# Softmax denominators from one joined total, in an attention kernel whose totals are built by accumulating transfers

**Profiler page.** How to read it: one execution, slowest core, us unless ns; L and a number is a source line. 1 busy time by engine, 2 the same in 40 slices (tenths; PEclk the granted TensorE clock), 3 DMA queues, 4 the chain that set the end, 5 groups by cost and what they waited for, 6 DMA issues and landing times. The chain is left out here.

```text
span 3182.2 us, 39186 instructions
## 1 busy us (share of the span) xinstructions
PE 3043.2 (96%) x14960; PEld 2034.7 (64%) x14960; DVE 2044.8 (64%) x2815; ACT 1403.7 (44%) x2505; POOL 1610.8 (51%) x528
## 2 busy tenths in 40 slices
PE   7989999999999999999999994899999989999999
PEld 5768655555555555555555532688888867888887
DVE  4647888888888888898888833733333365333333
ACT  3222566667666666666666662411111133111111
POOL 2000588888898888888888883221211122211110
PEclk9999999999999999999999997999999999999999
DMA  5483588888888888888887665010010121010001
GB/s 193 172 239 142 133 165 173 169 176 171 168 175 165 173 173 169 172 168 172 177 166 162 144 126 182 3 58 20 20 37 35 42 103 40 20 39 21 20 0 53
DMA packets 123370, 376.98 MB, mean 118 GB/s; under 512 B 11584, under 2 KB 28864, under 8 KB 96464
## 3 DMA queue, kind: packets, MB, share of 16 engines
q0 software_dynamic: 27648, 201.34, 31.6%
q1 hardware_dynamic: 95568, 173.57, 18.9%
HBM read 114.53 MB, written 58.72 MB: 54 GB/s over the span
## 5 line engine op out<-in xcount | busy, mean ns | idle before, releaser
L538 DVE TENSOR_REDUCE p_part<-p_smax 128x1 f32<-128x512 f32 x2048 | 1249.1, 680 | 118.7 <-PE p_smax L679 114.8
L442 ACT ACTIVATE p_prob<-p_sT 128x512 f32<-128x512 f32 x2048 | 1060.0, 603 | 482.0 <-PE p_sT L668 452.7
L218 POOL TENSOR_TENSOR p_pair_sum<-p_prob 128x2048 f32<-128x2048 f32 x192 | 900.5, 4690 | 75.6 <-ACT p_prob L442 41.8
L679 PE MATMUL p_smax<-p_kbuf,p_qbuf 96*128 96x512 f32 x2048 | 756.4, 411 | 9.4 <-DMA p_qbuf<-p_rows 7.5
L668 PE MATMUL p_sT<-p_qbuf,p_kbuf 97*128 97x512 f32 x2048 | 746.2, 405 | 12.6 <-ACT p_prob L442 11.5
L1141 PE MATMUL p_bank<-p_h,p_w_part 128*128 128x512 f32 x3072 | 720.1, 390 | 0.0
L1141 PEld LDWEIGHTS p_bank<-p_h,p_w_part 128*128 128x128 f32 x3072 | 576.5, 188 | 125.8
L679 PEld LDWEIGHTS p_smax<-p_kbuf,p_qbuf 96*128 96x128 f32 x2048 | 387.7, 189 | 282.1 <-DVE p_part L538 157.4
L668 PEld LDWEIGHTS p_sT<-p_qbuf,p_kbuf 97*128 97x128 f32 x2048 | 387.3, 189 | 180.4 <-ACT p_prob L442 124.2
L697 PE MATMUL p_o_ps<-p_prob,p_vbuf 128*32 128x512 f32 x4096 | 493.3, 599 | 0.0
L218 POOL TENSOR_TENSOR p_total<-p_prob 128x2048 f32<-128x2048 f32 x64 | 301.8, 4872 | 304.5 <-ACT p_prob L442 304.5
(11 more groups left out here) (74 smaller groups left out, 1455.1 us busy)
## 6 DMA issues: line engine op xcount, KB each, us to landing
p_total<-p_pair_sum POOLq DMA_DIRECT2D x192, 1024.0 KB, 7.2
qk_scr<-p_out_qk SPq DMA_DIRECT2D x128, 256.0 KB, 2.6
p_kbuf<-qk_scr SPq DMA_DIRECT2D x96, 256.0 KB, 7.9
p_qbuf<-qk_scr SPq DMA_DIRECT2D x96, 256.0 KB, 7.4
p_scratch<-in_w_blocks SPq DMA_DIRECT2D x16, 1536.0 KB, 6.3
p_xc<-in_xT SPq DMA_DIRECT2D x8, 1024.0 KB, 5.6
v_scr<-p_out_v SPq DMA_DIRECT2D x32, 256.0 KB, 2.0
p_vbuf<-v_scr SPq DMA_DIRECT2D x32, 256.0 KB, 8.7
```

What stands on the lines that cost most here:

```text
L218: pool.tensor_tensor(out, prob[:, at, :, :], prob[:, at + 1, :, :], ALU.add).then_inc(pair_added, 1)
L442: act.activation(prob[:, i % TILES, h, :], sT[:, s_bank(n), :], ACT.Exp, scale=SCALE).then_inc(exp_done, 1)
L538: dve.tensor_reduce(part[:, k // KC, k % KC:k % KC + 1], smax[:, slot, :], AX_X, ALU.max).then_inc(smax_free, 1)
L679: pe.matmul(smax[:, slot, :], qbuf[c % 4][0:ROWS, h, q * P:(q + 1) * P], kbuf[c // CPB % 2][0:ROWS, h, kc * CH:(kc + 1) * CH], start=True, ...
```

**Starting point.**

| what | value |
|---|---|
| median of 3 runs | 3183.96 us (3183.72 to 3186.98) |
| profiled execution, its own time | 3184.06 us |
| its span in the trace | 3182.2 us |
| busy: TensorE matmul | 3043.2 us (96%) |
| busy: VectorE | 2044.8 us (64%) |
| busy: GpSimd | 1610.8 us (51%) |
| busy: ScalarE | 1403.7 us (44%) |
| DMA queue of the accumulating transfers | 201.34 MB, 31.6% of 16 engines' span |

**Task.**

```python
def _attention(x, Wq, Wk, Wv, Wo):
    ...
    attn = jnp.einsum('blhd,bmhd->bhlm', q, k) / scale
    p = jax.nn.softmax(attn, axis=-1)
    o = jnp.einsum('bhlm,bmhd->blhd', p, v).reshape(B, L, D)
    return o @ Wo.T
...
x = x + _attention(_tc_rmsnorm(x, t, g1w, g1b, b1w, b1b), Wq, Wk, Wv, Wo)
return x + _swiglu(_tc_rmsnorm(x, t, g2w, g2b, b2w, b2b), gate_w, hid_w, out_w)
...
x = x + _L0_cond_ref(...)
```

**Modification.** The two totals of a chunk are joined by a further accumulating transfer, so that the denominators read one total with 4 matmuls instead of two totals with 8. They move from period 3 to period 5 of the next chunk, and VectorE's four reciprocals from one in each of periods 4 to 7 to two in each of periods 6 and 7. GpSimd makes each pair sum in two halves and issues the transfer of the sum before between them; `pair_sum` has 3 slots instead of 2.

```diff
--- before.py
+++ after.py
@@ -65,11 +65,14 @@
     PER = MAXES // PERIODS
     EXPS = MT * HG
     MSLOTS = 4
+    SUMS = 3
+    MOVED = PERIODS - 2
     ORDER = ("max", "exp", "max", "exp", "exp", "max", "exp", "max", "max", "max", "exp", "exp",
              "max", "exp", "max", "exp")
     QUARTER = MT // HG
     TILES = 4
-    DEN_PERIOD = 3
+    DEN_PERIOD = 5
+    MERGE_PAIR = 2
     BEFORE = MAXES + 1 + EARLY
     ITEMS = MAXES + 2
     AHEAD = 6
@@ -106,7 +109,7 @@
             ss = rig1.ps("ss", [P, CH])
             mod_ps = rig1.ps("mod_ps", [P, B, 4, KT])
         prob = rig.sb("prob", [P, TILES, HG, CH])
-        pair_sum = rig.sb("pair_sum", [P, 2, HG, CH])
+        pair_sum = rig.sb("pair_sum", [P, SUMS, HG, CH])
         total = rig.sb("total", [P, 2, 2, HG, CH])
         kbuf.append(rig.sb("kbuf1", [AUG, HG, L], F32R))
         qbuf.append(rig.sb("qbuf3", [AUG, HG, CH], F32R))
@@ -155,6 +158,7 @@
         pair_added = rig.sem("pair_added")
         pair_settled = rig.sem("pair_settled")
         total_in = [rig.sem(f"total_in{i}") for i in range(2)]
+        merged = rig.sem("merged")
         evacuated = rig.sem("evacuated")
         inverted = rig.sem("inverted")
         o_ready = rig.sem("o_ready")
@@ -202,27 +206,46 @@
                 pool.memset(kbuf[0][ROWS:AUG, :, :].bitcast(F32), 1.0).then_inc(k_ones[0], 1)
                 pool.wait_ge(k_ones[0], 1)
 
-                def add_pair(c, j):
-                    pool.wait_ge(exp_done, c * EXPS + 2 * HG * (j + 1))
+                def landed(c, j):
+
+                    pool.wait_ge(total_in[j % 2], c * 48 + 16 * (j // 2))
+
+                def add_half(c, j, half):
                     at = 2 * j % TILES
+                    heads = slice(half * HG // 2, (half + 1) * HG // 2)
+                    if half == 0:
+                        pool.wait_ge(exp_done, c * EXPS + 2 * HG * (j + 1))
                     if j < 2:
 
-                        if c > 1:
+                        if half == 0 and c > 1:
                             pool.wait_ge(smax_free, den_item(c - 1) + MSLOTS + 1)
-                        out = total[:, c % 2, j, :, :]
+                        out = total[:, c % 2, j, heads, :]
                     else:
 
-                        if not (c == 0 and j < 4):
-                            pool.wait_ge(total_in[j % 2], c * 48 + 16 * (j // 2 - 1))
-                        out = pair_sum[:, j % 2, :, :]
-                    pool.tensor_tensor(out, prob[:, at, :, :], prob[:, at + 1, :, :], ALU.add
+                        if half == 0 and j >= 2 + SUMS:
+                            landed(c, j - SUMS)
+                        elif half == 0 and c > 0:
+                            landed(c - 1, j - SUMS + MOVED)
+                        out = pair_sum[:, (c * MOVED + j - 2) % SUMS, heads, :]
+                    pool.tensor_tensor(out, prob[:, at, heads, :], prob[:, at + 1, heads, :], ALU.add
                                        ).then_inc(pair_added, 1)
-                    if j >= 2:
-
-                        pool.wait_ge(pair_added, c * PERIODS + j + 1)
-                        pool.sem_inc(pair_settled, 1)
-                        pool.dma_start(total[:, c % 2, j % 2, :, :], pair_sum[:, j % 2, :, :],
-                                       accum_op=ALU.add).then_inc(total_in[j % 2], 16)
+
+                def move_sum(c, j):
+
+                    pool.wait_ge(pair_added, 2 * (c * PERIODS + j + 1))
+                    if j >= 4:
+                        landed(c, j - 2)
+                    pool.sem_inc(pair_settled, 1)
+                    pool.dma_start(total[:, c % 2, j % 2, :, :],
+                                   pair_sum[:, (c * MOVED + j - 2) % SUMS, :, :],
+                                   accum_op=ALU.add).then_inc(total_in[j % 2], 16)
+
+                def merge(c):
+
+                    landed(c, PERIODS - 2)
+                    landed(c, PERIODS - 1)
+                    pool.dma_start(total[:, c % 2, 0, :, :], total[:, c % 2, 1, :, :],
+                                   accum_op=ALU.add).then_inc(merged, 16)
 
                 def normalize(c):
                     pool.wait_ge(evacuated, c + 1)
@@ -232,12 +255,21 @@
 
                 def chunk(c):
                     for j in range(PERIODS):
-                        add_pair(c, j)
+                        add_half(c, j, 0)
+                        if j > 2:
+                            move_sum(c, j - 1)
+                        elif j == 0 and c > 0:
+                            move_sum(c - 1, PERIODS - 1)
+                        if j == MERGE_PAIR and c > 0:
+                            merge(c - 1)
+                        add_half(c, j, 1)
                         if j == PERIODS - 1 and c > 0:
                             normalize(c - 1)
 
                 for c in range(STAGES):
                     chunk(c)
+                move_sum(STAGES - 1, PERIODS - 1)
+                merge(STAGES - 1)
                 normalize(STAGES - 1)
 
             @block.sync
@@ -438,7 +470,7 @@
 
                             act.wait_ge(pv_done, c * MT + i - TILES + 1)
                             if i % 2 == 0:
-                                act.wait_ge(pair_added, c * PERIODS + (i - TILES) // 2 + 1)
+                                act.wait_ge(pair_added, 2 * (c * PERIODS + (i - TILES) // 2 + 1))
                         act.activation(prob[:, i % TILES, h, :], sT[:, s_bank(n), :], ACT.Exp,
                                        scale=SCALE).then_inc(exp_done, 1)
                         if n == 2 * HG - 1 and c > 0:
@@ -586,8 +618,9 @@
                             copy_den(c - 1, item + at, (item + at) % MSLOTS)
                             den_at = item + at
                             at += 1
-                        if p >= DEN_PERIOD + 1 and c > 0:
-                            invert(p - DEN_PERIOD - 1, den_at)
+                        if p > DEN_PERIOD and c > 0:
+                            for piece in range(2):
+                                invert(2 * (p - DEN_PERIOD - 1) + piece, den_at)
 
                 dve.sem_inc(smax_free, MSLOTS)
                 for k in range(QKV):
@@ -700,14 +733,11 @@
                     mm.then_inc(pv_done, 1)
 
                 def denominators(c, item, slot):
-                    for part_n in range(2):
-                        pe.wait_ge(total_in[part_n], (c + 1) * 48)
+                    pe.wait_ge(merged, (c + 1) * 16)
                     pe.wait_ge(smax_free, item + 1)
-                    for part_n in range(2):
-                        for h in range(HG):
-                            mm = pe.matmul(smax[h * DH:(h + 1) * DH, slot, :], ones[:, :],
-                                           total[:, c % 2, part_n, h, :], start=(part_n == 0),
-                                           stop=(part_n == 1))
+                    for h in range(HG):
+                        mm = pe.matmul(smax[h * DH:(h + 1) * DH, slot, :], ones[:, :],
+                                       total[:, c % 2, 0, h, :], start=True, stop=True)
                     mm.then_inc(smax_ready, 1)
                     return mm
```

**After the run.** The kernel needs nearly the same time, 0.33% more.

| | before | after |
|---|---|---|
| median | 3184.65 us of 6 runs (3183.72 to 3186.98) | 3197.28 us of 6 runs (3190.82 to 3199.02) |
| ratio, 95% interval | | 1.0033 [1.0021, 1.0045] |
| profiled execution, its own time | 3184.06 us | 3190.82 us |

The changed kernel is slower: by 12.6 us between the medians, by about 10.5 us (0.0033 of 3184.65) by the ratio. The profiled execution of the changed kernel was its fastest, 6.8 us over that of before, so what the traces account for is the smaller difference.

What follows compares the result with a forecast made beforehand. TensorE was taken to bound the attention stage. Paired reciprocals (1.5 us a chunk) against the saving (0.97) gave 17 us over 32 chunks, the tail 7: 3184 + 17 + 7 = 3208 us, range 3162 to 3232.

Steps and rivals of the forecast that it cites:

- TensorE bounds the stage: Attention stage: TensorE runs its matmuls almost without a gap and sets the time; a VectorE reduction costs it only 1.3 us waiting.
- The saving: Denominator matmuls on TensorE's path: half of 62.3 us goes, about 0.97 us a chunk, 31 us in all.
- The pairs of reciprocals: VectorE, last period and next chunk's first: paired reciprocals make it late, 1.5 us a chunk of new waiting.
- an idle time of 0.20 us: TensorE, a few scores into the last period: idle behind VectorE already before the change, because only four score slots exist.
- half absorbed: Score slots and TensorE's pauses absorb half of the paired reciprocals' cost: about 3180 us, against 3160 us if all is absorbed.
- The tail: End of the attention stage: one more transfer landing, 7.2 us, adds straight to TensorE's 12.2 us wait for its last denominators.
- Nothing was put on GpSimd: GpSimd: losing 98.1 us of waiting for its own sums pays for halves and the extra 875 ns issue; no cost.

**Why the direction was right and the size was not.**

**The main cause.** The kernel went from 3184.65 to 3197.28 us because what the change adds is larger than what the four dropped matmuls give back. The matmuls give 0.86 us a chunk, 27 us: with them issued twice, the changed kernel became 27 us slower. The reciprocals moved into pairs take that back, with 0.82 us a chunk or 25 us: with only half of each reciprocal done, the changed kernel became 29 us faster and ended 18 us under the kernel before (0.0058 of 3185). So these two cancel, and the joining transfer makes the loss. At the end of the attention stage its landing stands alone on TensorE's path (6.9 us of TensorE's wait), and its wait in GpSimd's program costs 6.7 us by the run in which it was issued half a pair later (behind the second half of GpSimd's addition instead of between the halves). Without the join in the last chunk the kernel took 3184.33 us, a ratio to before of 1.0001.

In what follows a chunk has 8 periods, numbered 0 to 7, and VectorE is called late by the time from the end of a period's first score matmul to VectorE's reading of it.

**TensorE bounds the stage: right.** Both sides of the change show in the lengths of TensorE's periods, and adding the four matmuls back lengthened the period that holds them by all of their own 0.86 us.

**The saving, forecast as 31 us: right in kind, a little too large.** It halved the denominators' busy time of 1.95 us a chunk. The period that holds them was lengthened by 1.71 us before and by 0.85 us after, so 0.86 us a chunk, 27 us.

**The pairs of reciprocals, forecast as 1.5 us a chunk: the mechanism was right, and this is the term that was mis-sized.** The forecast took the second reciprocal of a pair (0.94 us) as making VectorE that much later in period 7 and again in period 0 of the next chunk, there less 0.4 us of slack, and nearly all of the lateness as a stall of TensorE; 0.94 + 0.94 - 0.4 comes to its 1.5. The lateness came about as forecast: in the trace VectorE is 1.43 us late in period 7 (1217.17 against 1215.74), where it was 0.38 us late before, and 0.45 us late in the next period. What it cost did not: period 7 grew by 0.74 us on the mean and the next one by 0.08, together 0.82 us. The four slots hold a part of the lateness: 0.45 us of it cost 0.08 us, and with half of each reciprocal VectorE was 0.6 us late and period 7 about as long as before (6.64 against 6.71 us). The forecast counted that part as a stall, in each of the two periods. It took as a sign of one an idle time of 0.20 us ahead of a weight load in period 7; the same 0.19 to 0.20 us stand in a period of before that has the usual 5.86 us (at 1203.03 and 1204.23). Two smaller errors point the same way: a pair takes 1.75 us, not twice 0.94, and period 7 of before held waits for the row maxima (7.5 us over the whole stage) that now pass unseen behind the stall. Moved into pairs in the kernel before, with nothing else changed, the reciprocals made VectorE 1.19 us late and cost 16 us.

So the net of these two, forecast as 17 us of loss, is about zero: 0.82 - 0.86 us a chunk. This is about the case that the forecast named as half absorbed. Its figure there, about 3180 us, is low by its own terms, which give 3184 - 31 + 24 + 7 = 3184 us; the rest up to the measured time is the wait in GpSimd's program, below, and what stays open. That the kernel became slower, as forecast, thus rests on the tail, which the forecast had, and on a wait that it did not have; to that extent the direction was luck.

**The tail, forecast as 7 us: right for the traced execution.** TensorE's wait for its last denominators went from 12.2 to 17.9 us, and without the join in the last chunk it is 11.0. From the last transposition to the first matmul of the next stage the time grew from 94.3 to 101.5 us. Elsewhere it was more: that stretch took 103.5 us with half of each reciprocal, 104.4 us with the denominators issued twice and 105.2 us with the transfer half a pair later.

**Nothing was put on GpSimd: wrong.** The forecast's reason was that GpSimd loses 98.1 us of waiting for its own sums, which pays for the halves and the extra issues. Its work did fit: those waits went, its busy time grew by 59.7 us (1610.8 to 1670.5), and it waited longer for ScalarE's exponentials than before (90.3 against 41.8 us). What was overlooked is that the joining transfer has to wait for the landing of the chunk's last pair sum, and that GpSimd waits there with half of a pair still unadded. It stood there for 45.2 us in all, 22 times, up to 7.9 us in the tail and 3.36 us in a single chunk that was followed up; in such chunks the wait reaches TensorE through ScalarE, and period 4 is 0.22 us longer on the mean, up to 1.7 us. With the transfer behind the second half period 4 is 5.83 us in every chunk, and the kernel takes 3191.92 us. The Trainium skill, DMA: Bandwidth & Descriptors, section "Two DMAs through the same engine are not ordered", says that a transfer that needs another's data has to wait for that one's semaphore, even on the same queue; so the place of the wait can be moved but the wait can't be dropped. No run here left it out.

**What stays open.** The changed kernel's six runs lie between 3190.82 and 3199.02 us, and the trace is that of the fastest. It accounts for 6.8 us: 1.8 over 31 chunks, 7.2 from the last transposition to the next stage, and 2.1 less ahead of them. Of the further 6 us of the median no trace was taken. The waits at the joining transfer aren't the whole of that spread, as it stayed 8 us wide where most of them were gone, and the kernel before, in 15 runs taken beside these, spread over 10 us. One place that varies is the last chunk. TensorE waits there for ScalarE in every period, and in some of them its granted clock fell to 0.50 or a little more, so mostly to the lower of its two levels (1.2 GHz), where TensorE had waited 0.2 to 0.5 us at a time just before; the multiplication by the values then took 3.3 to 3.6 us instead of 1.92. In the trace of the changed kernel this happens once ahead of the last values (first two lines: a usual one and the long one), in the trace of the kernel with the transfer half a pair later three times (last three lines):

```profile
1863.11 1.92 PE L730 MATMUL p_o_ps<-p_prob,p_vbuf 128*32 128x512 f32 x16
1868.54 3.47 PE L730 MATMUL p_o_ps<-p_prob,p_vbuf 128*32 128x512 f32 x16
```

```profile
1880.85 3.52 PE L730 MATMUL p_o_ps<-p_prob,p_vbuf 128*32 128x512 f32 x16
...
1887.93 3.56 PE L730 MATMUL p_o_ps<-p_prob,p_vbuf 128*32 128x512 f32 x16
...
1895.19 3.34 PE L730 MATMUL p_o_ps<-p_prob,p_vbuf 128*32 128x512 f32 x16
```

From the last transposition to the next stage the second one took 3.7 us more, which hides most of the 6.5 us that it gained over the chunks. The five slower runs of the changed kernel have a mean granted clock of 0.980 to 0.982, the fastest 0.984, which fits; that the last chunk is what made them slower is not shown.

**What to carry to other kernels.**

Work that is moved on an engine that keeps pace with the bottleneck costs by where it lands: compare what the engine has to do in one period with the period's length, and price only the part of a lag that the buffers between the two engines can't hold (here 0.45 us of lag cost 0.08 us, and 1.43 us cost 0.74). A transfer that depends on another transfer brings a wait into the issuing engine's own program; place it where that engine has just finished what others wait for, and not right behind another transfer in its queue. At the end of a stage a further link in a serial chain adds its own time, however well it hides in the middle: here 6.9 us of TensorE's wait.

**What the runs showed of the hardware that was not expected.**

Two accumulating transfers of 1 MB issued 0.59 us apart by GpSimd did not land side by side: the second took 11.5 us to land (median) instead of 7.0 to 7.3 us with more room ahead of it. That difference of some 4 us fell in a place with little slack, where TensorE then waited in all 32 chunks, and the kernel became 81 us slower (1.0286 against 1.0033).

A GpSimd addition of 1024 columns took 2.39 us (median) in the changed kernel where no transfer was issued just ahead of it, not far from half of the 4.60 us that 2048 columns took before. Right behind the issue of a transfer the two took 2.69 and 4.86 us. So a part of what a pair in halves costs beyond a whole one (twice 2.70 against 4.69 us on the mean) goes with the transfers that are issued between the halves, and not with the halving.
